# Cross-attention scores and transposes in 64-row halves, two heads side by side

**Profiler page.** How to read it: one execution, slowest core, us unless ns; L and a number is a source line. 1 busy time by engine, 2 the same in 40 slices (tenths; PEclk the granted TensorE clock), 3 DMA queues, 4 the chain that set the end, 5 groups by cost and what they waited for, 6 DMA issues and landing times.

```text
span 953.4 us, 22072 instructions
## 1 busy us (share of the span) xinstructions
PE 888.0 (93%) x7712; PEld 825.7 (87%) x7712; DVE 757.1 (79%) x1650; ACT 672.7 (71%) x2009; POOL 393.6 (41%) x506
## 2 busy tenths in 40 slices
PE   7999997999999999999987899899999976999998
PEld 6788787798989889898977798799899976899998
DVE  5887779788889898989887888788888886476664
ACT  6677658778788877878876877678878876233433
POOL 1215535335444344444354554555666654110010
PEclk9999998899999999999999999999999999899999
DMA  8231002144111111212151223323323213110100
GB/s 234 78 118 37 12 29 63 29 77 87 35 36 37 39 42 28 51 24 46 24 112 45 51 56 64 69 50 73 75 48 50 58 39 81 34 32 27 33 23 23
DMA packets 85748, 51.72 MB, mean 54 GB/s; under 512 B 43272, under 2 KB 79112, under 8 KB 85640
## 3 DMA queue, kind: packets, MB, share of 16 engines
q1 hardware_dynamic: 85640, 50.32, 21.6%
HBM read 41.64 MB, written 8.65 MB: 53 GB/s over the span
## 4 chain that ended last, share of the span: by engine, by line
PE 61%; ACT 13%; DVE 10%; DMA 6%; issue 5%; POOL 2%; SPq 2%; DVEq 0%; POOLq 0%; ACTq 0%
PE bank L1487 10%; PE bank L1488 8%; PE bank L1489 8%; PE bank L1732 5%; ACT p L842 5%; PE bank L1784 4%; PE bank L1785 3%; PE bank L1504 3%; DMA rsumT<-rsums_dram 3%; PE bank L1752 3%; PE bank L1803 2%; DMA rsums_dram<-rsum 2%; PE bank L1805 2%; PE bank L1804 2%; PE bank L1608 2%
## 5 line engine op out<-in xcount | busy, mean ns | idle before, releaser
L842 ACT ACTIVATE p<-bank,negmax 128x256 f32<-128x256 f32 (+1 forms) x512 | 208.0, 427 | 16.7 <-DVE negmax L1249 13.1
L630 POOL TENSOR_TENSOR oT_scaled<-oT,rsumT 128x256 f32<-128x256 f32 x128 | 97.7, 763 | 295.0 <-DMA rsumT<-rsums_dram 154.7
L1487 PE MATMUL bank<-hT_hi,w_hi 128*128 128x256 f32 x640 | 189.9, 297 | 8.8 <-DVE qkT_lo L1317 3.5
L1488 PE MATMUL bank<-hT_lo,w_hi 128*128 128x256 f32 x640 | 179.4, 280 | 0.0
L1489 PE MATMUL bank<-hT_hi,w_lo 128*128 128x256 f32 x640 | 179.3, 280 | 0.0
L1487 PEld LDWEIGHTS bank<-hT_hi,w_hi 128*128 128x128 f32 x640 | 121.5, 190 | 16.7 <-issue 10.3
L1489 PEld LDWEIGHTS bank<-hT_hi,w_lo 128*128 128x128 f32 x640 | 122.0, 191 | 0.0
L1488 PEld LDWEIGHTS bank<-hT_lo,w_hi 128*128 128x128 f32 x640 | 121.9, 190 | 0.0
L1784 PE MATMUL bank<-pT_hi,v_hi_lo 128*128 128x256 f32 (+1 forms) x384 | 102.0, 293 | 16.0 <-DVE oT L1285 11.6
L842 ACT ACTIVATION_READ_ACCUMULATOR p<-bank,negmax 128x1 f32 x512 | 109.8, 214 | 0.0
L852 ACT CAST pT_hi<-bank 128x512 fp32r<-128x512 f32 x128 | 68.9, 591 | 53.5 <-PE bank L1752 53.4
(11 more groups left out here) (204 smaller groups left out, 2689.4 us busy)
## 6 DMA issues: line engine op xcount, KB each, us to landing
rsumT<-rsums_dram SPq DMA_DIRECT2D x256, 64.0 KB, 3.3
w_stage<-in_weights SPq DMA_DIRECT2D x47, 256.0 KB, 5.2
x_in<-x_dram SPq DMA_DIRECT2D x24, 256.0 KB, 4.4
x_dram<-x_out SPq DMA_DIRECT2D x16, 256.0 KB, 4.1
l_x<-in_x SPq DMA_DIRECT2D x4, 512.0 KB, 5.0
x_dram<-l_out SPq DMA_DIRECT2D x4, 512.0 KB, 2.8
rsums_dram<-rsum SPq DMA_DIRECT2D x128, 2.0 KB, 3.8
out_dram<-x_out SPq DMA_DIRECT2D x8, 256.0 KB, 2.1
```

Source lines behind the costliest of these rows:

```text
L630: nc.gpsimd.tensor_tensor(on[:, :].rearrange("p (t q) -> p t q", t=NT), of[:, G % DEEP, :].rearrange("p (t q) -> p t q", t=NT), rT[:, G % ...
L842: last = nc.scalar.activation(p[:, G % 2, e, t * cols:(t + 1) * cols], scores_at(G, e, t), ACT.Exp, bias=negmax[:, G % 2, t, e:e + 1], acc ...
L1487: nc.tensor.matmul(dst, lh, rh, start=(i == 0), stop=False)
L1488: nc.tensor.matmul(dst, lh, rl, start=False, stop=False)
```

**Old kernel.**

| what | before |
|---|---|
| time, median of 3 runs | 951.3 us |
| the profiled execution's own time | 955.47 us |
| its span | 953.4 us |
| TensorE matmuls busy, whole span | 888.0 us (93%) |
| VectorE / ScalarE / GpSimd busy, whole span | 757.1 / 672.7 / 393.6 us |
| cross-attention's transposes, first and last start | 519.0 and 795.8 us |
| 694 to 726 us: TensorE, VectorE, ScalarE busy of 32 us | 31.20, 27.46, 27.36 us |
| 534 to 566 us: TensorE, VectorE, ScalarE busy of 32 us | 28.39, 27.72, 25.30 us |
| 506 to 762 us: longest total wait of TensorE's matmuls for one line | 4.1 us |

**Reference program.**

```python
def attention(x, ctx, Wq, Wk, Wv, Wo, bo):
    b, n, _ = x.shape
    m = ctx.shape[1]
    q = (x @ Wq).reshape(b, n, HEADS, D_HEAD)
    k = (ctx @ Wk).reshape(b, m, HEADS, D_HEAD)
    v = (ctx @ Wv).reshape(b, m, HEADS, D_HEAD)
    sim = jnp.einsum('bihd,bjhd->bhij', q, k) * SCALE
    attn = jax.nn.softmax(sim, axis=-1)
    out = jnp.einsum('bhij,bjhd->bihd', attn, v).reshape(b, n, HEADS * D_HEAD)
    return out @ Wo + bo
...
h = layernorm(x, ln1_g, ln1_b)
x = attention(h, h, a1_Wq, a1_Wk, a1_Wv, a1_Wo, a1_bo) + x
h = layernorm(x, ln2_g, ln2_b)
x = attention(h, context, a2_Wq, a2_Wk, a2_Wv, a2_Wo, a2_bo) + x
```

**Change tried.** The scores of the two heads are made by separate 64-row matmuls of 120 columns into two banks, in the order that the self-attention already has; even and odd steps now share the two banks by halves. The keys need no zeros, so their rounding and their low part are one instruction each instead of two, and the zero fills are gone. The transposes are made in 64-row halves, each half into a bank of its own, and the rounding reads both banks. In `step_cross` the product with the values stands ahead of the next step's scores. The scores of step G now wait for all exponentials of step G-1 (before: of step G-2), and its transposes for the low part of step G-1 (before: of step G-2).

```diff
         def score_bank(G, e):
-            return bank[(2 * G + e) % 3 if G < STEPS // 2 else G % 2]
+            return bank[(2 * G + e) % 3 if G < STEPS // 2 else e]
+
+        def cross_scores(G):
+            both = banks[:, 0:2, G % 2 * S:G % 2 * S + 2 * SC]
+            return both.rearrange("p e (t n) -> p t e n", t=NT)
...
         def pT_both(G):
-            return bank[4 + G % 2][0:SC, :].rearrange("p (e n) -> p e n", e=2)
+            both = banks[0:SC, 4:6, G % 2 * S:(G % 2 + 1) * S]
+            return both.rearrange("p h (a q) -> p h a q", q=DH)
+
+        def pT_cross(buf, G):
+            return buf[0:SC, G % 2, 0, :].rearrange("p (a h q) -> p h a q", h=2, q=DH)
...
-                    nc.scalar.copy(pTh[0:SC, G % 2, :, 0:S], pT_both(G)).then_inc(y["pT_hi"], 2)
+                    nc.scalar.copy(pT_cross(pTh, G), pT_both(G)).then_inc(y["pT_hi"], 2)
...
             def round_keys(b, c):
                 act.wait_ge(y["qk"], key_product(b, c))
-                for e in range(2):
-                    last = nc.scalar.copy(k_dst(kdh, c, e), k_src(b, c, e))
-                last.then_inc(y["qk_hi"], 1)
+                nc.scalar.copy(k_dst(qkh, c), k_src(b, c)).then_inc(y["qk_hi"], 1)
...
             def keys_low(b, c):
                 dve.wait_ge(y["qk_hi"], key_product(b, c))
-                for e in range(2):
-                    last = nc.vector.tensor_tensor(k_dst(kdl, c, e), k_src(b, c, e), k_dst(kdh, c, e).bitcast(F32),
-                                                   ALU.subtract)
-                last.then_inc(y["qk_lo"], 1)
+                nc.vector.tensor_tensor(k_dst(qkl, c), k_src(b, c), k_dst(qkh, c).bitcast(F32),
+                                        ALU.subtract).then_inc(y["qk_lo"], 1)
...
             def scores(G):
                 if G >= STEPS // 2:
-                    pe.wait_ge(y["exp"], max(STEPS, 2 * G - 2))
+                    pe.wait_ge(y["exp"], 2 * G)
                 pe.wait_ge(y["qk_lo"], products_until(b, g))
-                if b == B and g in (0, 4):
-                    pe.wait_ge(zeros_ready, 1 + g // 4)
                 for t in range(NT):
                     tt = slice(t * 128, (t + 1) * 128)
-                    if b < B:
-                        for n, (lhs, rhs) in enumerate(((qkh, qkh), (qkh, qkl), (qkl, qkh))):
...
-                    else:
-                        last = product(score_bank(G, 0)[:, t * S:t * S + 2 * SC],
-                                       [((qkh[:, g, 0, tt], qkl[:, g, 0, tt]), (kdh[:, g, :], kdl[:, g, :]))])
+                    for n, (lhs, rhs) in enumerate(((qkh, qkh), (qkh, qkl), (qkl, qkh))):
+                        for e in range(2):
+                            pr = slice(e * DH, (e + 1) * DH)
+                            last = nc.tensor.matmul(scores_at(G, e, t), lhs[pr, g, 0, tt], rhs[pr, g, 1, 0:cols_of(G)],
+                                                    start=(n == 0), stop=(n == 2))
...
             def transpose_p(G):
-                    pe.wait_ge(y["pT_lo"], 2 * G - 1 if G == STEPS // 2 else 2 * G - 2)
+                    pe.wait_ge(y["pT_lo"], 2 * G)
                     for e in range(2):
                         pe.wait_ge(y["exp"], 2 * G + e + 1)
                         for t in range(NT):
-                            last = nc.tensor.transpose(pT_both(G)[:, e, t * 128:(t + 1) * 128],
-                                                       p[:, G % 2, e, t * SC:(t + 1) * SC], ident[:, :])
+                            at = G % 2 * S + (e * NT + t) * DH
+                            for h in range(2):
+                                last = nc.tensor.transpose(bank[4 + h][0:SC, at:at + DH],
+                                                           p[h * DH:(h + 1) * DH, G % 2, e, t * SC:(t + 1) * SC],
+                                                           ident[h * DH:(h + 1) * DH, h * DH:(h + 1) * DH])
...
             def step_cross(G):
                 b, i = divmod(G, PAIRS)
                 more = b + 1 < 2 * B
+                weighted_values(G - 1)
                 if G + 1 < STEPS:
                     scores(G + 1)
-                weighted_values(G - 1)
                 transpose_p(G)
```

More of the change, by code:

```diff
@@ L248, in build @@
             rstd1 = sb("rstd_h", [128, NT], where=l1)
-            kdh = qkh[:, :, 1, 0:2 * SC]
-            kdl = qkl[:, :, 1, 0:2 * SC]
             gl = p[:, 0, 0, :].rearrange("p (a n) -> p a n", a=2)
@@ L256, in build @@
             fl = qkl[:, :, 0, :]
-        bank = [es.enter_context(nc.psum_tensor(f"bank{i}", [128, 512], F32)) for i in range(8)]
+        banks = es.enter_context(nc.psum_tensor("bank", [128, 8, 512], F32))
+        bank = [banks[:, i, :] for i in range(8)]
         consts_in = sem("consts_in")
@@ L264, in build @@
         half_b_ready = sem("half_b_ready")
-        zeros_ready = sem("zeros_ready")
-        zeros_step = sem("zeros_step")
         staged = [sem(f"weights_staged{i}") for i in range(STAGES)]
@@ L376, in k_bank, with k_src, k_dst @@
             return bank[3 if c == 1 or b == B else 7]
[L378 to L382, removed]
+        def k_src(b, c):
+            return k_bank(b, c)[:, 0:4 * SC].rearrange("p (g n) -> p g n", g=4)
+        def k_dst(buf, c):
+            return buf[:, 4 * c:4 * c + 4, 1, 0:SC]
         def q_bank(b, c):
@@ L418, in scores_at @@
                 return score_bank(G, e)[:, t * S:(t + 1) * S]
-            return score_bank(G, e)[:, t * S + e * SC:t * S + (e + 1) * SC]
+            at = G % 2 * S + t * SC
+            return score_bank(G, e)[:, at:at + SC]
         def cols_of(G):
@@ L638, in split_o @@
                                         ALU.subtract).then_inc(y["o_lo"], 1)
[L640 to L649, removed]
             def step(G):
                 b, i = divmod(G, PAIRS)
[L653 to L656, removed]
                 if i == 0:
@@ L1252, in row_max @@
                 else:
[L1253 to L1257, removed]
+                    nc.vector.tensor_reduce(negmax[:, G % 2, :, :], cross_scores(G), AX.X, ALU.max, negate=True
+                                            ).then_inc(y["negmax"], 2)
             def inverse_sums(G):
@@ L1274, in pT_low @@
                     dve.wait_ge(y["pT_hi"], 2 * G + 2)
-                    nc.vector.tensor_tensor(pTl[0:SC, G % 2, :, 0:S], pT_both(G),
-                                            pTh[0:SC, G % 2, :, 0:S].bitcast(F32),
+                    nc.vector.tensor_tensor(pT_cross(pTl, G), pT_both(G), pT_cross(pTh, G).bitcast(F32),
                                             ALU.subtract).then_inc(y["pT_lo"], 2)
@@ L1782, in weighted_values @@
                         vs = vv[0:r, j, (2 * g + e) * VW:(2 * g + e + 1) * VW]
-                        pc = slice(j * S, (j + 1) * S)
-                        nc.tensor.matmul(dst, vs, pTh[0:r, G % 2, e, pc], start=(j == 0), stop=False)
-                        last = nc.tensor.matmul(dst, vs, pTl[0:r, G % 2, e, pc], start=False, stop=(j == tiles - 1))
+                        row, at = (e, j) if cols == S else (0, e)
+                        pc = slice(at * S, (at + 1) * S)
+                        nc.tensor.matmul(dst, vs, pTh[0:r, G % 2, row, pc], start=(j == 0), stop=False)
+                        last = nc.tensor.matmul(dst, vs, pTl[0:r, G % 2, row, pc], start=False, stop=(j == tiles - 1))
                 last.then_inc(y["o"], 1)
```

**Forecast.** TensorE was taken to bound the kernel, through how far apart matmuls start. Transposes' 13 us plus 1.5 minus 3 for waiting steps gave 11 to 12 us less than 951.3: 940 us, between 929 and 949.

**Effect.** Change in run time: +1.5%.

| | before | after |
|---|---|---|
| time, median | 951.3 us (4 runs, 946.0 to 952.3) | 962.8 us (4 runs, 957.6 to 965.1) |
| ratio after to before | | 1.0146, 95% interval 1.0115 to 1.0177 |
| the profiled execution's own time | 955.47 us | 957.56 us |
| its span | 953.4 us | 955.5 us |
| cross-attention's transposes, first and last start | 519.0 and 795.8 us | 516.2 and 799.8 us |

The change made the kernel slower: by 1.5% by the ratio in the table, and by 1.2% (11.5 us) if the two medians are simply divided. Both lie inside the interval. The profiled execution of after is the shortest of its four and that of before lies 4 us above its median, so the two spans differ by 2 us only. The cross-attention inside them shows more: from the first transpose to the last it took 276.8 us before and 283.6 us after.

A forecast was written before the change was run, and what follows sets the result against it.

The forecast's parts named there:

- the first step that failed: Cross-attention scores: with the values' product in front, full steps don't wait for exponentials; steps with little projection work lose 3 us.
- The second step that failed: Cross-attention transposes: eight 64-row ones cost 0.24 us instead of 0.44, saving 0.20 us in each of 64 steps, 13 us.
- Scores: Cross-attention scores: six pairs of 64-row matmuls start 0.11 us apart like the six old matmuls, so nothing won.
- Keys: Merged key subtraction: 10 us less VectorE work, about as much off ScalarE, but only 1 to 2 us of time.
- The chain through the exponentials: Scores, transposes, rounding, exponentials in a row set most steps' length, each 0.15 us longer: 960 us; slower had chance 0.11.

**Why the prediction was wrong.**

940 us were forecast, between 929 and 949; 962.8 us were measured.

**The main cause of the slowdown, and the first step that failed: the values' product ahead of the scores.** The prediction said that "the values' product in front gives more room, so a full step does not wait". That looked only at the wait of the scores for the exponentials. The product has a wait of its own, for the low part of the probabilities, which VectorE makes late in its step; the old order had put the scores in front, and they filled that wait. Moving them back also delays VectorE's row maxima, and the low part stands behind these: in the third of a batch element's eight steps it ends 3.07 us after the start of the transposes instead of 2.60. TensorE then stands still for 0.75 us in the third step and for as long in the fourth. With the order alone changed in the old kernel, the low part ended after 3.08 us, TensorE waited 0.74 us at the same place, and the time went up by 1.07% (interval 0.72 to 1.43%; 957.5 beside 946.0 us), where the whole change has 1.46% (1.15 to 1.77%). By the lengths of the steps it is 1.5 us per batch element, 12 us over eight; the third, fourth and sixth step grew.

**The second step that failed, the largest term of the sum: 13 us from the transposes, and none came.** The prediction took 0.029 us for one 64-row transpose, and that is what they run at. But it subtracted the tail of the last one (0.22 us) and left out what stands behind it: the next 128-row matmul starts 0.35 us after the first of eight, and the following one 0.22 us after that, where 0.12 is usual. That makes 0.45 us against 0.44 us for the four old ones by the same count. With the transposes alone in halves the kernel took 947.2 us beside 946.0 us, ratio 1.0009 (0.9991 to 1.0028). A step that waits for nothing even grew there, from 4.54 to 4.67 us, since the first 64-row transpose starts 0.21 us after its predecessor where 0.12 is usual. Only behind scores that are in halves already do they gain something: with the old transposes put back into the changed kernel a batch element took 0.51 us more, 4 us for the kernel.

**Scores: no gain forecast, and a loss measured.** The pairs run 0.11 us apart, as forecast. Going from 128-row to 64-row matmuls costs 0.14 us on top, once a step; the prediction had no term for it. A step that waits for nothing grew from 4.54 to 4.68 us, which is this, since the way out of the new transposes and their own time come out even with the old ones (0.45 and 0.44 us). With scores in halves and the transposes in the old form such a step took 4.81 us, 0.27 more than before: there the change of shape is paid on the way in and again ahead of the transposes.

**Keys: right in kind, far too small.** 1 to 2 us were forecast for the whole kernel, because the engines relieved "do not set the pace". On average they don't; in the second and sixth step TensorE waited for the low part of the keys. With the keys' rounding and low part in two parts again the changed kernel took 1.15 us more per batch element, 9.2 us over eight, and 9.2 us more by the medians; by the ratios (1.0206 against 1.0146) 5.7 us.

**The chain through the exponentials: named, but not what happened.** The prediction's strongest way to the other side was that the scores' new wait for the exponentials of the step before sets the length of most steps, 960 us. It was near in time and wrong in cause, so its nearness is luck: in the changed kernel the scores don't wait between 506 and 775 us, the product in front of them does. The wait is real all the same. With the product put behind scores and transposes the changed kernel took 995.6 us, with the old order (scores, product, transposes) 992.1 us; in the first of these TensorE waited up to 1.7 us at a time for the exponentials and then fell to half clock. The new place of the product therefore can't simply be given up: with both steps' scores in the same two banks, it covers a larger wait than the one that it opens. Whether 64-row scores in banks of their own, with the old order and the old wait, would avoid both was not run.

**The account.** Three changes, made one after the other, lead from before to after: first the order alone, then scores and transposes in halves (with the shared banks and their waits, and without the zero fills), then the keys merged. Per batch element: order +1.52 us; halves +0.96 (35.83 - 34.87); keys -1.15; together +1.33. Times eight: 12.2, 7.7 and -9.2 us, 10.6 us in all. By the medians, each against its own before: +11.5, then +20.7, then +11.5 us. By the ratios: +1.07%, then +2.06%, then +1.46%. What is left to the 11.5 us between the medians is less than the spread of the runs. The second of the three is a difference of two kernels; scores in halves alone were not put into the old kernel. Against the forecast, the two failed steps weigh about the same: the order cost 12 us where nothing was put down for it, and the transposes' 13 us did not come.

It stays open how much of the whole is the clock. In the profiled execution of after, TensorE waited 1.65 us in the first batch element, again at the values' product, and then ran at half clock; before did not at that place, but did elsewhere. Four executions of after had mean clocks from 0.968 to 0.980 and the order of their times was that of their clocks. The mean of the four is 0.9743, that of the thirteen executions of before beside the experiments 0.9806. If all the missing clock were lost time, the difference of 0.006 would be 6 us of 960; that is an estimate of the most that more time at half clock can have cost. The cost of the order doesn't hang on it: with the order alone changed the mean clock was 0.985, above that of before, and the kernel still took 11.5 us more.

**What to carry to other kernels.**

An instruction stands between two others not only for its own sake: before moving work forward in an in-order engine, ask for each moved piece which wait ends last ahead of it, and what the piece that used to stand there was covering. A block of matmuls in another tile shape has a price at its entry and its exit; read it from the starts of the two matmuls behind the block and not from the block's own rows, and gather all work of one shape in one place. Work of an engine that is idle a fifth of the time can still be what the pacing engine waits for in two steps out of eight.

**What the runs showed of the hardware that was not expected.**

The change from 128-row to 64-row matmuls costs 0.14 us on the way in: the first start 0.09 us late, the second 0.05. The way from 64-row scores to 128-row transposes, in the changed kernel with the old transposes, costs as much: the first of them starts 0.20 us after its predecessor and the second 0.16 us later, where 0.11 is usual. On the way out of eight 64-row transposes the next start is 0.12 us late (0.35 us where eight at 0.029 would take 0.23) and the one behind it 0.10 us. Behind the four 128-row transposes of before, the next start comes 0.08 us early (0.36 us where four at 0.11 would take 0.44) and the one behind it 0.08 us late, so these two make up for each other: the old block costs no more than its own four distances, the new one 0.22 us more than its eight.

A 64-row matmul of 120 columns in pairs, a 128-row one of 120 and one of 240 columns all start 0.11 us apart: with new weights for each, halving the columns from 240 to 120 saved nothing.

Short waits can cost more than their length. In the changed kernel a single wait of 1.65 us in the first batch element, with one of 0.75 us before it, was followed by half clock. Stretches of after: us, busy us of TensorE's matmuls, its weight loads, VectorE, ScalarE and GpSimd (instructions), PEclk, DMA share, GB/s.

```profile
532.00:536.00 4.00, 2.35 (x19) 1.65 (x18) 3.44 (x8) 3.98 (x13) 2.87 (x4) 1.00 0.29 98
536.00:540.00 4.00, 4.00 (x31) 3.88 (x27) 3.82 (x7) 3.23 (x12) 1.69 (x1) 0.50 0.11 23
540.00:544.00 4.00, 4.00 (x31) 3.78 (x30) 1.34 (x3) 1.54 (x4) 2.25 (x3) 0.50 0.41 93
```

Four us with TensorE busy for 2.35 are followed by 8 us at half clock, in which it looks fully busy. In the old kernel with the order alone changed, a wait of 1.66 us at the same place and one of 0.77 us behind it were followed by 3.4 us at half clock. In the changed kernel the fifth step of that batch element took 7.34 us; in the second to sixth it took 3.97.
